# Five raw slots in place of four for the loaded feature pairs of a two-side network kernel

## The chip, the cores and the metric

The kernel runs on one core of one Trainium2 chip. The time is that of one execution on the device, in microseconds (us), as the median of repeated runs. The profile is that of one further execution, with a span (first to last instruction) and a time of its own.

## The reference

Two batches of 512 rows with 5120 features go through the same first layer; what comes out is joined, and three small layers follow:

```python
out1 = white_features @ w_in.T + b_in          # 512x5120 @ 5120x256
out2 = black_features @ w_in.T + b_in
x = clip(concatenate([out1, out2], axis=1), 0, 1)
x = clip(x @ w_h1.T + b_h1, 0, 1)              # 512 -> 32
x = clip(x @ w_h2.T + b_h2, 0, 1)              # 32 -> 32
return x @ w_out.T + b_out                     # 32 -> 1
```

Nearly all the work is the first layer, a product over 5120 features, in float32.

## The kernel before

**Data.** The host lays weights, white and black features side by side: 5120 rows (one per feature) of 256 + 512 + 512 columns. A tile is 128 rows, a pair is two tiles, and the 5120 features are 20 pairs, numbered 0 to 19. A pair in SBUF is 128 partitions x 2560 float32 (1280 KB) and lies in a raw slot, `raw0` to `raw3`.

**Split.** Each float32 is split into a high part, rounded to float32r, and a low part, the rest: `hi` by ScalarE (ACT, line 248), `lo` by VectorE (DVE, lines 321 and 351). TensorE (PE) multiplies hi by hi, hi by lo and lo by hi, and adds all of it up in PSUM. The parts lie in six slots of their own, `hi0` to `hi5` and `lo0` to `lo5`. A row of the profile such as `x_acc<-hi,lo` names the features' part first and the weights' part second.

**Kinds of pairs.** `KINDS = "PPPPSPSPSPSPSPSPSPSP"`. A pair of kind P is multiplied plainly (line 454, 24 matmuls). A pair of kind S takes Strassen's seven products (line 507, 21 matmuls: each product for the three combinations of parts): DVE first makes sums of blocks of the raw pair (lines 366 to 383), ACT takes their high part (lines 294, 296), DVE their low part (line 395); "plain" in names (`plain_hi`, `plain_lo`) are the blocks that are used without a sum.

**Low part of the weights by DMA.** For the P pairs from 5 on and the S pairs from 8 on (`by_dma`, 14 pairs) the low part of the weights isn't made by DVE. ACT writes minus the raw weights into `lo` (line 255, `negated_weights`), and GpSimd (POOL) issues a DMA which adds the high part of the same weights to them, rounded on the way, from DRAM (line 444, 256 KB); it is called an accumulation here. TensorE waits for its landing (`weights_landed`) only where it comes to the products with the weights' low part.

**Queues.** SyncE (SP) issues all loads of pairs but a third of the first tile on one DMA queue (q1 in the profile): pairs 0 to 3 by tiles, pair 4 in two halves (lines 229, 230), and each pair from 5 on in one DMA (line 232). Ahead of each load from pair 4 on, SP waits until the pair that lay in the slot has had its low part taken, which is DVE's last reading of it. POOL's accumulations go through another queue (q0). SP is in order: a load that waits holds back all behind it. What orders the work on PE, ACT and DVE is the order in which the code is written, with semaphores between them; `loads(p)` is the count that a pair's semaphore must have reached.

Of the kernel before, what the change touches and what calls it, by code (L numbers as in the profile page):

```python
# [10 lines left out]

P = 128
TC = 2
RAW_SLOTS = 4
PART_SLOTS = 6


# [13 lines left out]
KINDS = "PPPPSPSPSPSPSPSPSPSP"  # L31
# [16 lines left out]
def build(nc, features, params, bias_rows, out):  # L48
    n_features, width = features.shape
    batch = out.shape[0]  # L50
    pairs, pair_width = n_features // (P * TC), width * TC
# [26 lines left out]
    EARLY = 2  # L78
    strassen = [p for p in range(pairs) if KINDS[p] == "S"]
    first_s, last_s = strassen[0], strassen[-1]  # L80
    final = last_s + 1
    assert first_s == RAW_SLOTS and final == pairs - 1 and KINDS[last_s - 1] == "P"

    BANKS = (2, 0, 3, 1)
    part_slots, taken = [], 0
# [8 lines left out]
    def tiles_split(p, t):  # L94
        return TC * KINDS[EARLY:p].count("P") + t + 1
# [11 lines left out]
    for kind in "PS":  # L107
        same = [p for p in by_dma if KINDS[p] == kind]
        for p, q in zip(same, same[2:]):
            assert slots_free_at[q] > p  # L110

    def loads(p):
        return 16 * (p // RAW_SLOTS)

    pair_dram = features.rearrange("(c p t) n -> c p (t n)", p=P, t=TC)
    out_dram = out.rearrange("(j n) o -> j (n o)", j=quarters)
# [1 line left out]
    with ExitStack() as ctx:  # L118
        def sb(name, shape, dt):
            return ctx.enter_context(nc.sbuf_tensor(name, shape, dt))  # L120
# [4 lines left out]
        def sem(name):  # L125
            return ctx.enter_context(nc.semaphore(name))

        raw = [sb(f"raw{s}", [P, pair_width], F32) for s in range(RAW_SLOTS)]
        hi = [sb(f"hi{s}", [P, pair_width], F32R) for s in range(PART_SLOTS)]
# [25 lines left out]
        HALF_BANK = slice(0, P // 2)  # L155

        first_loaded = [sem(f"first_loaded{i}") for i in range(len(FIRST_PARTS))]
        tile_loaded = [sem(f"tile_loaded{n}") for n in range(1, RAW_SLOTS * TC)]
        pair_loaded = [sem(f"pair_loaded{s}") for s in range(RAW_SLOTS)]
        weights_negated = sem("weights_negated")  # L160
        weights_lo = {kind: [sem(f"weights_lo_{kind}{n}") for n in range(2)] for kind in "PS"}
# [6 lines left out]
        early_lo = sem("early_lo")  # L168
        hi_ready = sem("hi_ready")
        lo_ready = sem("lo_ready")  # L170
# [4 lines left out]
        plain_lo = sem("plain_lo")  # L175
# [29 lines left out]
        def weights(tensor):  # L205
            return tensor[:, :].rearrange("p (t n) -> p t n", t=TC)[:, :, W]

        def at(t, cols):
            return slice(t * width + cols.start, t * width + cols.stop)

        @block.sync
        def _(sp):
            for part in (0, 2):
                cols = FIRST_PARTS[part]
                sp.dma_start(raw[0][:, cols], pair_dram[0, :, cols]).then_inc(first_loaded[part], 16)
            for n in range(1, RAW_SLOTS * TC):
                p, t = divmod(n, TC)
                sp.dma_start(raw[p][:, at(t, ALL)], pair_dram[p, :, at(t, ALL)]).then_inc(tile_loaded[n - 1], 16)

            for p in range(RAW_SLOTS, pairs):  # L220
                s = p % RAW_SLOTS
                if p - RAW_SLOTS < EARLY:
                    sp.wait_ge(early_lo, 2 * ((p - RAW_SLOTS) * TC + 1))
                elif KINDS[p - RAW_SLOTS] == "P":
                    sp.wait_ge(lo_ready, tiles_split(p - RAW_SLOTS, TC - 1))
                else:
                    sp.wait_ge(plain_lo, 2 * strassen.index(p - RAW_SLOTS) + 2)
                if p == first_s:
                    sp.dma_start(raw[s][:, at(0, ALL)], pair_dram[p, :, at(0, ALL)]).then_inc(half_loaded, 16)
                    sp.dma_start(raw[s][:, at(1, ALL)], pair_dram[p, :, at(1, ALL)]).then_inc(pair_loaded[s], 16)  # L230
                else:
                    sp.dma_start(raw[s][:, :], pair_dram[p]).then_inc(pair_loaded[s], 16)

            sp.dma_start(par[:, :], params).then_inc(params_loaded, 16)
            sp.dma_start(h1_bias[:, :], bias_rows[0, 0:P].rearrange("(p c) -> p c", c=1)).then_inc(biases_loaded, 16)
            sp.dma_start(h2_bias[:, :], bias_rows[0, P:2 * P].rearrange("(p c) -> p c", c=1)).then_inc(biases_loaded, 16)
            sp.dma_start(y_bias[:, :], bias_rows[0, 2 * P:2 * P + quarters].rearrange("(p c) -> p c", c=1)).then_inc(biases_loaded, 16)

            sp.wait_ge(y_ready, 2)
            sp.dma_start(out_dram, y[:, :]).then_inc(y_stored, 16)  # L240
            sp.wait_ge(y_stored, 16)

        @block.scalar
        def _(act):
            act.dma_start(raw[0][:, WHITE_1], pair_dram[0, :, WHITE_1]).then_inc(first_loaded[1], 16)

            def high_part(s, r, cols, signal):
                act.activation(hi[s][:, cols], raw[r][:, cols], ACT.Copy).then_inc(signal, 1)  # L248

            def negated_weights(p):  # L250
                s, r = part_slots[p][0], p % RAW_SLOTS
                act.wait_ge(pair_loaded[r], loads(p))
                if slots_free_at[p]:
                    act.wait_ge(pairs_used, slots_free_at[p])
                act.activation(weights(lo[s]), weights(raw[r]), ACT.Copy, scale=-1.0).then_inc(weights_negated, 1)  # L255

            for part, cols in enumerate((WHITE_0, WHITE_1, BLACK)):
                act.wait_ge(first_loaded[part], 16)
                high_part(0, 0, cols, first_hi)

            for n in range(1, EARLY * TC):
                p, t = divmod(n, TC)
                act.wait_ge(tile_loaded[n - 1], 16)
                for cols in HALVES:
                    high_part(part_slots[p][0], p, at(t, cols), early_hi)

            for p in range(EARLY, pairs):
                r = p % RAW_SLOTS
                if p == first_s:
                    act.wait_ge(half_loaded, 16)  # L270
                    for cols in PLAIN_0:
                        high_part(part_slots[p][0], r, cols, half_hi)
                if p >= RAW_SLOTS:
                    act.wait_ge(pair_loaded[r], loads(p))
                if slots_free_at[p] and p not in by_dma:
                    act.wait_ge(pairs_used, slots_free_at[p])
                if KINDS[p] == "P":
                    for t in range(TC):
                        if p < RAW_SLOTS:
                            act.wait_ge(tile_loaded[p * TC + t - 1], 16)  # L280
                        high_part(part_slots[p][0], r, at(t, ALL), hi_ready)
                else:
                    plain, summed = part_slots[p]
                    made = 5 * strassen.index(p) + 1
                    if p == first_s:
                        act.activation(hi[plain][:, PLAIN_1], raw[r][:, PLAIN_1], ACT.Copy).then_inc(plain_hi, 2)
                    else:
                        for cols in PLAIN:
                            high_part(plain, r, cols, plain_hi)

                    if p != first_s:
                        negated_weights(p + 1)
                    act.wait_ge(sums_made, made + 3)
                    act.activation(hi[summed][:, 0:D2.stop], sums[:, 0:D2.stop], ACT.Copy).then_inc(sums_hi, 1)  # L294
                    act.wait_ge(sums_made, made + 5)
                    act.activation(hi[summed][:, D2.stop:D4.stop], sums[:, D2.stop:D4.stop], ACT.Copy).then_inc(sums_hi, 1)  # L296
                    if p == first_s:
                        negated_weights(p + 1)
                    elif p != last_s:
                        negated_weights(p + 2)  # L300

            act.wait_ge(last_plain_used, 1)
            act.activation(q1_copy, q1[:, :], ACT.Copy).then_inc(q1_copied, 1)

            act.wait_ge(biases_loaded, 48)
            act.wait_ge(q1_copied, 1)
            act.activation(h1_acc[:, 0:P], zeros, ACT.Identity, bias=h1_bias[:, :]).then_inc(h1_preset, 1)
            act.wait_ge(joined_sums, 2)
            act.activation(h2_acc[0][:, HALF_BANK], zeros[:, HALF_BANK], ACT.Identity,
                           bias=h2_bias[:, :]).then_inc(h2_preset, 1)  # L310
            act.wait_ge(joined_sums, 4)
            act.activation(h2_acc[1][:, HALF_BANK], zeros[:, HALF_BANK], ACT.Identity,
                           bias=h2_bias[:, :]).then_inc(h2_preset, 1)
            act.wait_ge(y_summed, 1)
            act.activation(y[:, COLUMN_HALVES[0]], y_acc[0][0:quarters, HALF_BANK], ACT.Identity,
                           bias=y_bias[:, :]).then_inc(y_ready, 1)
# [347 lines left out]
```

## Time and profile before

| | |
|---|---|
| median of 3 runs | 116.93 us |
| the three runs | 115.15, 116.93, 117.58 us |
| the profiled execution: its time, its span | 115.09 us, 113.3 us |
| TensorE busy, share of the span | 110.0 us, 97% |
| VectorE busy | 102.3 us, 90% |
| ScalarE busy | 73.9 us, 65% |
| granted clock of TensorE | 1.0 throughout |
| read from HBM | 30.02 MB, 265 GB/s over the span |

Outside the span lie 1.8 us of the profiled execution's time. That execution took about as long as the shortest of the three runs. The page gives busy time by engine and in 40 slices; the timeline gives the instructions in order, with the idle time ahead of each and what ended it; the DMA view gives for each issue the time from its start on the issuing engine to its landing, and for each queue how much of 16 engines' time its packets took.

### The profile page before, as it was taken

How to read it: one execution, taken by the hardware profiler on the slowest of the kernel's cores; microseconds unless marked ns; L12 is line 12 of the kernel's file. 1: busy time of each engine (PE TensorE's matmuls, PEld its weight loads, DVE VectorE, ACT ScalarE, POOL GpSimd, SP SyncE). 2: the span in 40 equal slices, each digit the busy share in tenths (PEclk: the TensorE clock that was granted, in tenths of full speed). 3: DMA queues.
4: the chain of work that ended last, by engine and by line, in shares of the span. 5: the costliest groups of instructions: out<-in, count | busy, mean ns of one | idle time of the engine just before them, and what ended most of it. 6: DMA issues, size and time to landing. Idle time of an engine off the chain costs nothing.

```text
span 113.3 us, 1341 instructions
## 1 busy us (share of the span) xinstructions
PE 110.0 (97%) x508; PEld 88.5 (78%) x508; DVE 102.3 (90%) x110; ACT 73.9 (65%) x82; POOL 15.5 (14%) x18
## 2 busy tenths in 40 slices
PE   7999999999999999999999999999999999999982
PEld 2488888888888888888888888888888888888851
DVE  0566899999999999999999999999999999999972
ACT  4448876499749928992994699199559919631101
POOL 0000000004123030303023030303303030000000
PEclk9999999999999999999999999999999999999999
DMA  2999999999999997999999999999999915000000
GB/s 61 411 369 410 416 425 439 414 427 423 379 353 287 308 268 222 254 351 326 350 284 319 328 286 302 312 294 281 393 325 348 160 16 81 0 0 0 0 6 1
DMA packets 8150, 30.11 MB, mean 266 GB/s; under 512 B 972, under 2 KB 4816, under 8 KB 6224
## 3 DMA queue, kind: packets, MB, share of 16 engines
q1 hardware_dynamic: 4192, 26.22, 61.2%
q0 software_dynamic: 3808, 3.67, 20.9%
q10 hardware_dynamic: 144, 0.13, 0.5%
q8 instruction: 4, 0.07, 0.2%
q14 instruction: 2, 0.02, 0.0%
HBM read 30.02 MB, written 0.00 MB: 265 GB/s over the span
## 4 chain that ended last, share of the span: by engine, by line
PE 94%; DMA 3%; DVE 1%; ACT 0%; issue 0%
PE x_acc L454 58%; PE q L507 19%; PE x_acc L507 14%; DMA raw<-features 3%; PE q L608 1%; ACT hi L248 0%; PE q L621 0%; DVE h_act L431 0%; PE q L625 0%; DVE y L437 0%; PE x_acc L625 0%; DVE h_act L434 0%
## 5 line engine op out<-in xcount | busy, mean ns | idle before, releaser
L248 ACT ACTIVATE hi<-raw 128x1280 fp32r<-128x1280 f32 (+5 forms) x45 | 43.2, 1019 | 5.3 <-DMA raw<-features 5.3
L321 DVE TENSOR_TENSOR lo<-raw,hi 128x512 fp32r<-128x512 f32 (+6 forms) x32 | 30.2, 979 | 2.7 <-ACT hi L248 2.3
L454 PE MATMUL x_acc<-lo,hi 128*128 128x512 f32 x96 | 28.0, 389 | 0.0
L454 PE MATMUL x_acc<-hi 128*128 128x512 f32 (+1 forms) x98 | 26.4, 386 | 0.2 <-ACT hi L248 0.2
L444 POOL DMA_DIRECT2D lo<-features x14 | 15.4, 1097 | 76.5 <-ACT lo L255 76.5
L454 PE MATMUL x_acc<-hi,lo 128*128 128x512 f32 x96 | 25.9, 389 | 0.0
L395 DVE TENSOR_TENSOR lo<-sums,hi 128x2560 fp32r<-128x2560 f32 x8 | 22.6, 2820 | 0.2 <-ACT hi L296 0.2
L294 ACT ACTIVATE hi<-sums 128x1280 fp32r<-128x1280 f32 x8 | 10.2, 1276 | 18.7 <-DVE sums L379 18.7
L454 PEld LDWEIGHTS x_acc<-hi 128*128 128x128 f32 x98 | 18.2, 188 | 4.1 <-DVE hi L325 0.4
L454 PEld LDWEIGHTS x_acc<-lo,hi 128*128 128x128 f32 x96 | 17.9, 188 | 3.9 <-DVE lo L321 0.2
L454 PEld LDWEIGHTS x_acc<-hi,lo 128*128 128x128 f32 x96 | 18.0, 188 | 3.7
L351 DVE TENSOR_TENSOR lo<-raw,hi 128x2048 fp32r<-128x2048 f32 x7 | 16.0, 2291 | 0.2
L507 PE MATMUL q<-lo,hi 128*128 128x512 f32 x32 | 10.2, 389 | 0.0
L507 PE MATMUL q<-hi,lo 128*128 128x512 f32 x32 | 10.2, 389 | 0.0
L296 ACT ACTIVATE hi<-sums 128x1280 fp32r<-128x1280 f32 x8 | 10.1, 1258 | 0.0
L507 PE MATMUL q<-hi 128*128 128x512 f32 x32 | 9.8, 389 | 0.0
L255 ACT ACTIVATE lo<-raw 128x512 fp32r<-128x512 f32 x14 | 8.6, 616 | 0.1
L375 DVE TENSOR_TENSOR sums<-raw 128x1024 f32<-128x1024 f32 x7 | 8.5, 1219 | 0.0
L507 PE MATMUL x_acc<-lo,hi 128*128 128x512 f32 x24 | 8.2, 389 | 0.0
L507 PE MATMUL x_acc<-hi,lo 128*128 128x512 f32 x24 | 8.2, 389 | 0.0
L507 PE MATMUL x_acc<-hi 128*128 128x512 f32 x24 | 8.0, 389 | 0.0
L507 PEld LDWEIGHTS q<-hi,lo 128*128 128x128 f32 x32 | 6.0, 188 | 1.3
(43 smaller groups left out, 68.6 us busy)
## 6 DMA issues: line engine op xcount, KB each, us to landing
raw<-features SPq DMA_DIRECT2D x15, 1280.0 KB, 8.5
raw<-features SPq DMA_DIRECT2D x9, 640.0 KB, 9.4
lo<-features POOLq DMA_DIRECT2D x14, 256.0 KB, 10.6
raw<-features SPq DMA_DIRECT2D x2, 256.0 KB, 3.5
par<-params SPq DMA_DIRECT2D x1, 131.0 KB, 8.4
raw<-features ACTq DMA_DIRECT2D x1, 128.0 KB, 3.2
h_bias<-bias_rows SPq DMA_DIRECT2D x2, 0.5 KB
y_bias<-bias_rows SPq DMA_DIRECT2D x1, 0.0 KB
```

The source lines that it names most:

```text
L248: act.activation(hi[s][:, cols], raw[r][:, cols], ACT.Copy).then_inc(signal, 1)
L255: act.activation(weights(lo[s]), weights(raw[r]), ACT.Copy, scale=-1.0).then_inc(weights_negated, 1)
L294: act.activation(hi[summed][:, 0:D2.stop], sums[:, 0:D2.stop], ACT.Copy).then_inc(sums_hi, 1)
L296: act.activation(hi[summed][:, D2.stop:D4.stop], sums[:, D2.stop:D4.stop], ACT.Copy).then_inc(sums_hi, 1)
L321: dve.tensor_tensor(lo[s][:, cols], raw[r][:, cols], hi[s][:, cols].bitcast(F32), ALU.subtract).then_inc(signal, n)
L351: dve.tensor_tensor(features_of(lo[s]), features_of(raw[r]), features_of(hi[s]).bitcast(F32), ALU.subtract).then_inc(lo_ready, TC)
L375: dve.tensor_tensor(by_half[:, :, D1], b11_b22, b12_twice, ALU.add).then_inc(sums_made, 1)
L395: dve.tensor_tensor(lo[summed][:, :], sums[:, :], hi[summed][:, :].bitcast(F32), ALU.subtract).then_inc(sums_lo, 1)
L444: pool.dma_start(weights(lo[part_slots[p][0]]), pair_dram[p].rearrange("p (t n) -> p t n", t=TC)[:, :, W].bitcast(F32R), accum_op=ALU.add) ...
L454: return pe.matmul(x_acc[b][:, cols], w_part[s][:, at(t, slice(half * P, (half + 1) * P))], x_part[s][:, at(t, x_cols)], start=start, stop ...
L507: return pe.matmul(bank[:, :], w_part[w_slot][:, w], x_part[x_slot][:, x], start=start, stop=stop, skip_group_check=True)
L608: last = pe.matmul(h1_acc[j * units:(j + 1) * units, 0:P], par[:, b * units:(b + 1) * units], x_act[:, b, j * quarter:(j + 1) * quarter], ...
```

## The change

There is a fifth raw slot. Pairs 0 to 3 are still loaded by tiles and 4 is still the first S pair, for which the number 4 gets a name of its own (`IN_TILES`). The load of pair p waits for pair p-5 in place of p-4, and for nothing where there is no such pair (pair 4). Pairs lie in slot p mod 5; the instructions of PE, ACT, DVE and POOL stay what they were, in the same order.

```diff
-RAW_SLOTS = 4
+RAW_SLOTS = 5
+
+IN_TILES = 4
...
     def loads(p):
-        return 16 * (p // RAW_SLOTS)
+        return 16 * ((p - IN_TILES) // RAW_SLOTS + 1)
...
-            for p in range(RAW_SLOTS, pairs):
+            for p in range(IN_TILES, pairs):
                 s = p % RAW_SLOTS
-                if p - RAW_SLOTS < EARLY:
-                    sp.wait_ge(early_lo, 2 * ((p - RAW_SLOTS) * TC + 1))
-                elif KINDS[p - RAW_SLOTS] == "P":
-                    sp.wait_ge(lo_ready, tiles_split(p - RAW_SLOTS, TC - 1))
-                else:
-                    sp.wait_ge(plain_lo, 2 * strassen.index(p - RAW_SLOTS) + 2)
+
+                had = p - RAW_SLOTS
+                if 0 <= had < EARLY:
+                    sp.wait_ge(early_lo, 2 * (had * TC + 1))
+                elif had >= 0 and KINDS[had] == "P":
+                    sp.wait_ge(lo_ready, tiles_split(had, TC - 1))
+                elif had >= 0:
+                    sp.wait_ge(plain_lo, 2 * strassen.index(had) + 2)
```

On SP's queue, from the two halves of pair 4 on, before (a name such as `raw1` is the slot, the semaphore in brackets is the one waited for):

```order
L229 DMA raw0<-features 128x1280 [waits early_lo]
L230 DMA raw0<-features 128x1280
L232 DMA raw1<-features 128x2560 [waits early_lo]
L232 DMA raw2<-features 128x2560 [waits lo_ready]
L232 DMA raw3<-features 128x2560 [waits lo_ready]
L232 DMA raw0<-features 128x2560 [waits plain_lo]
L232 DMA raw1<-features 128x2560 [waits lo_ready]
```

and of the change, for the same pairs 4 to 9:

```order
L234 DMA raw4<-features 128x1280
L235 DMA raw4<-features 128x1280
L237 DMA raw0<-features 128x2560 [waits early_lo]
L237 DMA raw1<-features 128x2560 [waits early_lo]
L237 DMA raw2<-features 128x2560 [waits lo_ready]
L237 DMA raw3<-features 128x2560 [waits lo_ready]
L237 DMA raw4<-features 128x2560 [waits plain_lo]
```

Pair 4's halves wait for nothing now, and each later load stands behind the wait that the load of the pair ahead of it had: pair 8 behind `lo_ready` of pair 3, pair 9 behind `plain_lo` of pair 4.

On ACT the instructions around pair 5's and pair 7's negated weights (line 255, `lo<-raw`) and the high parts between them read, before:

```order
L255 ACTIVATE lo0<-raw1 128x2x256 [waits pairs_used,pair_loaded1]
L248 ACTIVATE hi0<-raw1 128x1280 [waits pair_loaded1]
L248 ACTIVATE hi0<-raw1 128x1280
L248 ACTIVATE hi1<-raw2 128x128 [waits pairs_used,pair_loaded2]
L248 ACTIVATE hi1<-raw2 128x1792
L255 ACTIVATE lo3<-raw3 128x2x256 [waits pairs_used,pair_loaded3]
```

and of the change:

```order
L260 ACTIVATE lo0<-raw0 128x2x256 [waits pairs_used,pair_loaded0]
L253 ACTIVATE hi0<-raw0 128x1280 [waits pair_loaded0]
L253 ACTIVATE hi0<-raw0 128x1280
L253 ACTIVATE hi1<-raw1 128x128 [waits pairs_used,pair_loaded1]
L253 ACTIVATE hi1<-raw1 128x1792
L260 ACTIVATE lo3<-raw2 128x2x256 [waits pairs_used,pair_loaded2]
```

Only the raw slots and their semaphores have other numbers; nothing is moved on ACT.

## Rows read from the trace of the kernel before

**Rows 1.** The page: busy time by engine, and the last rows of its slices.

```profile
PE 110.0 (97%) x508; PEld 88.5 (78%) x508; DVE 102.3 (90%) x110; ACT 73.9 (65%) x82; POOL 15.5 (14%) x18
...
PEclk9999999999999999999999999999999999999999
```

**Rows 2.** Waits, whole span: engine, line, releaser: us in total, times, longest.

```profile
ACT hi L294 <- DVE sums L379: 18.7, 8, 2.7
...
ACT hi L248 <- DMA raw<-features: 5.3, 9, 1.7
...
PE x_acc L454 <- ACT hi L248: 0.2, 1, 0.2
```

**Rows 3.** The page: DMA queues, and the issues with KB and us to landing.

```profile
q0 software_dynamic: 3808, 3.67, 20.9%
...
raw<-features SPq DMA_DIRECT2D x15, 1280.0 KB, 8.5
...
lo<-features POOLq DMA_DIRECT2D x14, 256.0 KB, 10.6
```

**Rows 4.** Timeline of SyncE's queue: start, us, loads of pairs 4, 7, 8, 9, 11, 19.

```profile
8.83 0.33 SPq L229 DMA_DIRECT2D raw<-features  x1
...
19.50 0.33 SPq L232 DMA_DIRECT2D raw<-features  x1
...
25.04 0.33 SPq L232 DMA_DIRECT2D raw<-features  x1
...
30.38 0.33 SPq L232 DMA_DIRECT2D raw<-features  x1
...
40.72 0.33 SPq L232 DMA_DIRECT2D raw<-features  x1
...
81.00 0.33 SPq L232 DMA_DIRECT2D raw<-features  x1
```

**Rows 5.** Busy time of the engines by stretch; last: clock, DMA share, GB/s.

```profile
20.00:30.00 10.00, 10.00 (x45) 8.28 (x45) 9.68 (x12) 8.38 (x9) 1.22 (x1) 1.00 1.01 424
...
50.00:80.00 30.00, 30.00 (x134) 24.86 (x133) 29.65 (x28) 22.68 (x25) 6.52 (x6) 1.00 1.06 312
```

**Rows 6.** DMA issues of 25 to 26.1 us: the load of pair 8, pair 5's accumulation.

```profile
raw<-features SPq DMA_DIRECT2D x1, 1280.0 KB, 8.3
...
lo<-features POOLq DMA_DIRECT2D x1, 256.0 KB, 8.2
```

**Rows 7.** DMA queues in 31 to 32 us: packets, MB, share of 16 engines.

```profile
q0 software_dynamic: 157, 0.16, 98.0%
...
q1 hardware_dynamic: 15, 0.10, 27.6%
```

**Rows 8.** DMA issues of 40 to 41 us: pair 11's load, pair 9's accumulation.

```profile
raw<-features SPq DMA_DIRECT2D x1, 1280.0 KB, 9.4
...
lo<-features POOLq DMA_DIRECT2D x1, 256.0 KB, 13.6
```

**Rows 9.** DMA issue of 45.5 to 46.5 us: pair 10's accumulation.

```profile
lo<-features POOLq DMA_DIRECT2D x1, 256.0 KB, 12.3
```

**Rows 10.** Timelines: start, us, engine, line, op; [idle before <-releaser].

```profile
8.78 1.37 ACT L248 ACTIVATE hi<-raw 128x768 fp32r<-128x768 f32 x2 [1.04 <-DMA raw<-features]
...
10.32 1.07 PE L454 MATMUL x_acc<-hi 128*128 128x512 f32 x4
...
25.98 1.22 POOL L444 DMA_DIRECT2D lo<-features  x1 [25.54 <-ACT lo L255]
...
35.02 1.98 PE L454 MATMUL x_acc<-hi,lo 128*128 128x512 f32 x8
...
40.60 1.09 POOL L444 DMA_DIRECT2D lo<-features  x1 [3.55 <-ACT lo L255]
...
50.17 0.63 ACT L255 ACTIVATE lo<-raw 128x512 fp32r<-128x512 f32 x1
...
55.42 0.61 PE L454 MATMUL x_acc<-hi,lo 128*128 128x512 f32 x2
```

More of the change, by code:

```diff
@@ L81, in build @@
     final = last_s + 1
-    assert first_s == RAW_SLOTS and final == pairs - 1 and KINDS[last_s - 1] == "P"
+    assert first_s == IN_TILES and final == pairs - 1 and KINDS[last_s - 1] == "P"
     BANKS = (2, 0, 3, 1)
@@ L157, in build @@
         first_loaded = [sem(f"first_loaded{i}") for i in range(len(FIRST_PARTS))]
-        tile_loaded = [sem(f"tile_loaded{n}") for n in range(1, RAW_SLOTS * TC)]
+        tile_loaded = [sem(f"tile_loaded{n}") for n in range(1, IN_TILES * TC)]
         pair_loaded = [sem(f"pair_loaded{s}") for s in range(RAW_SLOTS)]
@@ L215, in _ @@
                 sp.dma_start(raw[0][:, cols], pair_dram[0, :, cols]).then_inc(first_loaded[part], 16)
-            for n in range(1, RAW_SLOTS * TC):
+            for n in range(1, IN_TILES * TC):
                 p, t = divmod(n, TC)
                 sp.dma_start(raw[p][:, at(t, ALL)], pair_dram[p, :, at(t, ALL)]).then_inc(tile_loaded[n - 1], 16)
-            for p in range(RAW_SLOTS, pairs):
+            for p in range(IN_TILES, pairs):
                 s = p % RAW_SLOTS
-                if p - RAW_SLOTS < EARLY:
-                    sp.wait_ge(early_lo, 2 * ((p - RAW_SLOTS) * TC + 1))
-                elif KINDS[p - RAW_SLOTS] == "P":
-                    sp.wait_ge(lo_ready, tiles_split(p - RAW_SLOTS, TC - 1))
-                else:
-                    sp.wait_ge(plain_lo, 2 * strassen.index(p - RAW_SLOTS) + 2)
+                had = p - RAW_SLOTS
[5 more added lines that the diff above has]
+                    sp.wait_ge(plain_lo, 2 * strassen.index(had) + 2)
                 if p == first_s:
@@ L272, in _ @@
                         high_part(part_slots[p][0], r, cols, half_hi)
-                if p >= RAW_SLOTS:
+                if p >= IN_TILES:
                     act.wait_ge(pair_loaded[r], loads(p))
@@ L278, in _ @@
                     for t in range(TC):
-                        if p < RAW_SLOTS:
+                        if p < IN_TILES:
                             act.wait_ge(tile_loaded[p * TC + t - 1], 16)
```

## The prediction

> **What bounds the kernel now.** I read the page first. TensorE is busy for 110.0 of the 113.3 us at a granted clock of 1.0 in every slice [rows 1]. The waits say the same from the other side: TensorE's only wait inside the first layer is one of 0.2 us, for ScalarE near the start, while the long waits belong to ScalarE, 18.7 us in 8 waits for the sums that VectorE makes, and 5.3 us in 9 waits for loads [rows 2]. In this execution the end is set by TensorE's matmuls in a row, and what loads do matters only where it makes TensorE wait.
>
> The second view is the timeline, read for how close each supplier comes to that. TensorE comes to the same place of a P pair every two pairs: pair 5's products with the weights' low part start at 35.02 us, pair 9's at 55.42 [rows 10], so a pair takes it (55.42 - 35.02) / 4 = 5.10 us. Loads follow at nearly the same pace: from pair 11's to pair 19's, (81.00 - 40.72) / 8 = 5.04 us each [rows 4].
>
> The third view is that of the DMA engines. They are full: share 1.01 at 424 GB/s in 20 to 30 us, 1.06 at 312 GB/s in 50 to 80 [rows 5]. A share over 1 says that transfers of both queues overlapped. A pair of 1.31 MB at 424 GB/s is 3.1 us of all engines. The 14 accumulations took 20.9% of the span [rows 3], that is 0.209 x 113.3 / 14 = 1.7 us each. A pair therefore needs 4.8 us of the DMA engines in each 5.10 us of TensorE. They are the second bound, 6% behind the first.
>
> **The margins.** Three places are thin, each the difference of a landing and of its use.
> - Pair 5's accumulation: issued at 25.98 us [rows 10], 8.2 us to landing [rows 6], landed at 34.18; TensorE needs it at 35.02 and has 0.84 us.
> - Pair 9's: issued at 40.60, 13.6 us to landing [rows 8], landed at 54.20; needed at 55.42 [rows 10], 1.2 us.
> - Pair 11's load: issued at 40.72 [rows 4], 9.4 us to landing [rows 8], landed at 50.12; ScalarE takes it at 50.17 [rows 10], 0.05 us. Behind that stands ScalarE's next wait for sums, of which there are 8 with 2.3 us on average [rows 2], so that a load may come some 2 us late before VectorE feels it; the accumulation issued after it is late at once, however.
>
> **The change, part by part.**
>
> *Pair 4's two halves* lose their wait (8.83 us) [rows 4] and go out behind the seven tiles. What they could gain is an earlier landing. The queue is in order and the engines already full, so the halves still land behind the tiles: 0. What they could cost is the tiles ahead. If transfers of one queue shared the engines, the tile that ScalarE splits at 8.78 us would come late; TensorE's matmuls of pair 1 start at 10.32 [rows 10], and ScalarE's two halves of 0.69 us each leave 10.32 - 8.78 - 0.69 = 0.85 us. I take 0, with up to 1 us as the other end.
>
> *Loads of pairs 5 to 8.* Pair 8's load moves from 25.04 to 19.50 us, since it now stands where pair 7's stood [rows 4]. In 20 to 30 us the engines move 424 GB/s without a gap [rows 5]. More work queued behind full engines lands no sooner: 0 for the path. The accumulation of pair 5 starts in that stretch too, as before.
>
> *Loads of pairs 9 to 19* go out one pair, about 5 us, earlier: pair 9's at 25.04 in place of 30.38 us. This is the first place where the queue is longer than it was. ScalarE and VectorE gain no instruction from it, since after pair 4 they wait for each other and not for loads [rows 2], and VectorE is busy for 29.65 of 30 us in 50 to 80 [rows 5]. The margin of pair 11's load grows from 0.05 us towards 5. In the profiled execution that is worth 0, because TensorE didn't wait there. In a slower one it takes a late load away.
>
> *The accumulations* are what pays, if anything does. Before, in 31 to 32 us, their queue took 98.0% of the engines' time and the loads' 27.6% [rows 7]: between pair 8's load and pair 9's, issued only at 30.38, the accumulation had the engines nearly to itself. In the changed kernel pair 9's load already stands in the queue at that moment. What that costs depends on how an engine shares itself between its two queues, and the trace bounds it. The lower bound is that it stays at 8.2 us to landing: pair 8's load, issued at 25.04 with 8.3 us to landing [rows 6], was still under way until 33.3 and held some of the engines all through the accumulation, and yet the accumulation landed 0.84 us behind it. The upper bound is the longest row, 13.6 us, or the next, 12.3 us for pair 10 [rows 8, 9], where loads were close behind each other. With these, pair 5's accumulation would land at 25.98 + 12.3 = 38.3 to 25.98 + 13.6 = 39.6, and TensorE would wait 3.3 to 4.6 us at 35.02.
>
> I take the lower bound. An accumulation that had to share fairly, transfer by transfer, with a queue that is never empty could not have finished 0.84 us behind pair 8's load on the slowest engine; it looks as if an engine serves one queue's share of a whole DMA and then the other's. If so, an accumulation waits behind one load's part at most (3.1 us) and then needs its own 1.7 us, with any number of loads queued behind: nothing changes for it.
>
> The Trainium skill, DMA: Bandwidth & Descriptors, section "Queues, rings and completion order", says that a DMA engine goes round its queues and takes a whole packet, typically 9 to 17 descriptors, from one before it turns to the next. By that rule the sum below stands; by turns of single descriptors it would be the second rival's. The stretch of 31 to 32 us [rows 7] agrees with the rule without proving it.
>
> *The small loads* behind SP's last pair go out 5 us earlier and are needed by nobody until the first layer ends: 0.
>
> **Sum.** Against the profiled execution's own 115.09 us (span 113.3 and 1.8 around it): 0 + 0 + 0 + 0 = 115.1 us. The median of the three runs is 116.93, that is 1.84 us more, and the third run 2.5 more, which no row of this execution explains. What can differ between executions is how late DMAs land, and there are two kinds of thin margin of like size, loads and accumulations. The change widens the first and not the second. So I take half of the 1.84 us away: 115.09 + 0.92 = **116.0 us**, 0.8% below the median.
>
> **Rivals.**
> - *Nothing moves at all.* The excess of the usual run lies with the accumulations or outside the kernel, and the median stays at 116.9. For it: the wider margin is one that ScalarE's slack of some 2 us partly covered already. Against it: nothing.
> - *Accumulations starve, slower.* Mechanism and place as above: at 35.02 us TensorE waits 3.3 to 4.6 us for pair 5's weights. The profiled time would be 118.4 to 119.7, and with the 1.84 us of the usual run up to 121.5; likeliest about 119.5. It decides from 0.84 us of additional lateness. For it: margins of 0.84 and 1.2 us, and accumulations that grew from 8.2 to 13.6 us once both queues ran close. It is paid about once, for TensorE then runs late against DMAs that keep their pace; the queue ahead is at most one pair longer, 3.1 us of DMA work, which the 0.3 us free per pair repay slowly. Against it: what the accumulation did behind load 8 [rows 6, 7].
> - *Late loads were all of it.* The usual run falls to the matmuls' own time, 115.1, or 1.6% below the median; with a median that itself moves by 1% (the three runs span 2.1%) it could show as over 2% faster, about 114.5. It can't be faster than TensorE's row of matmuls allows.
> - *The start suffers*: up to 1 us, 117 to 118, within 2%.
> - *The change doesn't do what it says*: only if a load waited behind something else on SP. The loads are alone on that queue and each has one wait, so I give it nothing.
>
> **How the numbers follow.** A change of under 2% is about what a measurement of this kernel can't tell from none. Chances: the forecast (115.1 to 116.5) 0.37, nothing moves (116.5 to 117.5) 0.22, starved accumulations 0.28, of which 0.03 stay under 119.3, fully late loads 0.09, of which 0.06 come out over 2% faster, the start 0.04, of which 0.01 is over 2%. That gives faster 0.06, same 0.68, slower 0.26. The range runs from 114.8, below the matmuls' own time by what two medians differ, to 119.6: above it lies about half of the starved case, 0.13, and below it some 0.04. The likeliest case's own range is 115.1 to 116.5.
>
> **What would show it.** Right: no wait of TensorE in the first layer but one near the start; pair 5's accumulation still 8 to 9 us to landing; load 8 landed at about 33 us; later loads with over 8.5 us to landing, since they queue for longer, but none that ScalarE waits for. Wrong: a wait of TensorE at about 35 us behind the weights' low part, accumulations of 12 us and more from the first one on, or waits of ScalarE for tiles in the first 15 us that are longer than 5.3 us in all.

## The result and the profile after

| | before | changed |
|---|---|---|
| runs first timed together | 115.15, 116.93, 117.58, 120.09, 120.44, 120.07 us | 119.47, 119.53, 118.11, 118.07, 119.38, 120.97 us |
| median of these | 118.82 us | 119.42 us |
| profiled execution: time, span | 115.09, 113.3 us | 119.47, 117.6 us |

Ratio 1.026, with a 95% interval of 1.018 to 1.034: slower, though whether by more than 2% the interval leaves open. I had forecast 116.0 us and a small gain. The kernel before spreads widely, and why it does turned out to be half of the answer; where a ratio is given here, runs well above a kernel's fastest are left out of it.

TensorE's waits in the changed kernel (engine, line, releaser: us in total, times, longest) answer to [rows 2]:

```profile
PEld x_acc L459 <- DMA lo<-features: 3.0, 1, 3.0
...
PE x_acc L459 <- DMA lo<-features: 2.6, 1, 2.6
...
PE x_acc L459 <- ACT hi L253: 1.6, 2, 1.2
```

There was one of 0.2 us; now there are two places (PE is the matmuls' wait, PEld that of the weight loads ahead of them). In TensorE's timeline (start, us, then what; [idle before <-releaser]):

```profile
8.90 1.25 PE L459 MATMUL x_acc<-hi 128*128 128x512 f32 x4 [1.17 <-ACT hi L253]
...
39.28 2.11 PE L459 MATMUL x_acc<-hi,lo 128*128 128x512 f32 x8 [2.55 <-DMA lo<-features]
```

The second is pair 5's products with the weights' low part, at 39.28 us where [rows 10] have 35.02. Of these 4.26 us, 1.5 had come in by the start of pair 5 (31.40 before, 32.94 now), 1.3 of them at the second tile (7.60 before, 8.90 now), and 2.7 came at pair 5, where TensorE stood idle for 2.55. Together they are the 4.3 us between the spans, so after pair 5 nothing more is lost. The DMA issues of that pair, of 25 to 26 us for the load (pair 9's now) and 26 to 27 us for the accumulation, with KB and us to landing:

```profile
raw<-features SPq DMA_DIRECT2D x1, 1280.0 KB, 11.4
lo<-features POOLq DMA_DIRECT2D x1, 256.0 KB, 12.5
```

The accumulation took 12.5 us in place of 8.2 [rows 6]. What it met in the engines stands in the queues' rows (packets, MB, share of 16 engines) for 31 to 32 us, which answer to [rows 7], and for 34 to 35 us:

```profile
q1 hardware_dynamic: 41, 0.34, 82.6%
q0 software_dynamic: 32, 0.03, 20.2%
...
q1 hardware_dynamic: 40, 0.34, 83.3%
q0 software_dynamic: 41, 0.04, 25.9%
```

Before, the accumulations' queue moved 157 packets in that microsecond and the loads' 15. Now it is 32 against 41, later 41 against 40: one transfer of each queue in turn. A load's transfer is a row of 10240 bytes, the accumulation's is one of 1024.

### The profile page after: what moved, and what is told of

Same layout as the page of the kernel before. It is cut to its first block, busy times and chain, and to the rows that moved or that the text cites. A ratio compares the mean times of both kernels' runs of the same rounds, so it can differ in the third digit from the quotient of the medians.

```text
span 117.6 us, 1341 instructions
## 1 busy us (share of the span) xinstructions
PE 110.2 (94%) x508; PEld 88.2 (75%) x508; DVE 102.4 (87%) x110; ACT 74.9 (64%) x82; POOL 15.5 (13%) x18
## 4 chain that ended last, share of the span: by engine, by line
PE 64%; DMA 21%; DVE 5%; SPq 4%; ACT 3%; issue 1%; ACTq 0%
PE x_acc L459 34%; PE q L512 16%; PE x_acc L512 12%; DMA lo<-features 11%; DMA raw<-features 10%; SPq L221 3%; DVE lo L326 2%; ACT hi L253 1%; PE q L613 1%; ACT hi L301 1%; ACT hi L299 1%; DVE sums L384 1%; SPq L218 1%; DVE sums L382 1%; DVE sums L371 1%
## 5 line engine op out<-in xcount | busy, mean ns | idle before, releaser
L512 PEld LDWEIGHTS q<-hi 128*128 128x128 f32 x32 | 6.0, 188 | 1.2
```

Of the source, the lines that this page charges most:

```text
L512: return pe.matmul(bank[:, :], w_part[w_slot][:, w], x_part[x_slot][:, x], start=start, stop=stop, skip_group_check=True)
```

## The experiments

In all of them "before" is the kernel before, run beside them on the same chip. That makes 49 further runs of it: 13 beside the first four experiments, 7 beside the next four, 29 beside the last four.

**Is it the change, or an execution?** The kernel before, unchanged:

> The kernel before, unchanged, looked at once more. Theory A (the fifth slot keeps the load queue full, so that pair 5's accumulation is served at half the pace): TensorE has no wait at pair 5's low weights, the accumulation lands within 9 us of its issue, 115.1 to 117.6 us. Rival B (what the profile of the changed kernel shows is how any execution looks on another chip or day: a late second tile at the start, a late accumulation): this look too has a wait of 2 us or more at pair 5, or 1 us or more at the second tile, and its time is 118 to 120.5 us.

Measured: 116.93, 118.52, 119.96, 119.08 us, against 115.02 to 120.65 for the 13 runs of the same kernel beside it; the ratio came out as 1.028 (1.012 to 1.044) for no change at all. A ratio of that size from so few runs isn't proof here. The profiled execution (116.93 us) had the late second tile, and no wait at pair 5:

```profile
9.34 1.24 PE L454 MATMUL x_acc<-hi 128*128 128x512 f32 x4 [0.97 <-ACT hi L248]
```

So the 1.3 us at the start are an execution's luck, and not the change's: SyncE's seven tile issues took 4.47 us from start to end in this profile and 4.53 in the changed kernel's, against 3.29 in the first profile of the kernel before and 3.38 to 3.63 in those of the three five-slot kernels that ran beside this one.

The changed kernel, unchanged:

> The changed kernel, unchanged. Theory A: every execution has the wait at pair 5, 2 us or more, no run below 117.5 us, while the kernel before beside it has runs at 115.0 to 115.6. Rival B (the two differ by the luck of an execution): runs at 115.0 to 116 here too, and a profile without the wait is possible.

Measured: 119.62, 117.84, 119.97, 120.01 us. With the six above, ten runs, none under 117.84. The kernel before had 29 of its 49 under 117. The profiled execution (119.62 us) had the wait of 2.9 us at pair 5 again, without a late start (span 117.8 us):

```profile
37.94 3.54 PE L459 MATMUL x_acc<-hi,lo 128*128 128x512 f32 x8 [2.88 <-DMA lo<-features]
```

and behind it, in the busy times by stretch (granted clock third from the end), something of its own:

```profile
35.00:38.00 3.00, 0.12 (x2) 0.06 (x1) 3.00 (x2) 3.00 (x5) 1.09 (x1) 1.00 1.01 369
38.00:40.00 2.00, 2.00 (x5) 1.56 (x6) 2.00 (x2) 1.53 (x1) 0.00 (x0) 0.56 1.10 312
40.00:42.00 2.00, 2.00 (x7) 1.58 (x6) 1.97 (x4) 0.42 (x1) 0.00 (x0) 0.59 1.13 412
42.00:44.00 2.00, 2.00 (x11) 1.65 (x10) 1.97 (x4) 1.42 (x3) 1.09 (x1) 1.00 1.12 280
```

After the idle stretch TensorE's clock was granted at half, 1.2 in place of 2.4 GHz, for most of 4 us. That is 2 x 0.44 + 2 x 0.41 = 1.7 us lost on top of the 2.9: 113.3 + 2.9 + 1.7 = 117.9, and the span is 117.8.

The kernel before, profiled once more, this time in a bad execution:

> The kernel before once more, for the row of an execution that isn't its best. Theory A: if the look is at 117 us or more, it has either a late tile at the start or a wait for pair 5's accumulation, in which one or a few of its 16 parts landed after 35 us and the others by 33; never all 16 late as in the changed kernel.

Measured: 120.28 and 116.65 us; the profile is of the first, span 118.5 us. It has the very wait:

```profile
38.56 2.94 PE L454 MATMUL x_acc<-hi,lo 128*128 128x512 f32 x8 [3.12 <-DMA lo<-features]
```

with 12.7 us to the accumulation's landing. Its queues in 31 to 32 us, in 33 to 34 and in 34 to 35:

```profile
q0 software_dynamic: 166, 0.16, 103.3%
q1 hardware_dynamic: 15, 0.09, 23.5%
...
q1 hardware_dynamic: 42, 0.42, 101.1%
q0 software_dynamic: 3, 0.00, 1.9%
...
q1 hardware_dynamic: 37, 0.38, 99.9%
q0 software_dynamic: 2, 0.00, 1.3%
```

Nearly all of the accumulation went through in its gap, as in [rows 7], and then two or three packets trickled out in each microsecond. The trace's landing events of the 16 parts say the rest: fifteen by 33.2 us, one at 38.5. In the changed kernel's first profile all sixteen landed between 38.3 and 39.2.

Here, too, half clock followed the wait (busy times by stretch, the clock third from the end):

```profile
40.00:42.00 2.00, 2.00 (x6) 1.59 (x5) 2.00 (x3) 0.40 (x1) 0.00 (x0) 0.50 1.24 286
42.00:44.00 2.00, 2.00 (x8) 1.54 (x8) 1.93 (x4) 1.34 (x2) 1.09 (x1) 0.75 0.75 229
```

With 0.90 in 38 to 40 us that is 2 x (0.10 + 0.50 + 0.25) = 1.7 us lost, and 113.3 + 3.1 + 1.7 = 118.1 of the 118.5 us.

**Undo the cost and keep the slot.** Pair 5's weights without an accumulation, in the kernel with five slots:

> Five slots, but the low part of pair 5's weights is made by VectorE (two subtractions that are 256 columns wider, some 0.6 us more of VectorE in all) in place of the negation on ScalarE and the accumulation. Theory A: the wait of 2.6 to 3.0 us at about 36 us goes, no accumulation is as near its use (the next, pair 7's, has some 6 us), and the profiled time falls by 2 to 3 us to 116.5 to 117.5. If VectorE's margin is thinner than the 0.6 us, short waits of TensorE for VectorE take up to 0.6 us of it back. Rival B: the time stays at 119 to 119.5 us, since it comes from the start and from spread.

```diff
-    by_dma = [p for p in range(first_s, pairs) if KINDS[p] == "P" or p in strassen[2:]]
+    by_dma = [p for p in range(first_s + 2, pairs) if KINDS[p] == "P" or p in strassen[2:]]
...
-                    if p == first_s:
-                        negated_weights(p + 1)
-                    elif p != last_s:
+                    if p != first_s and p != last_s:
                         negated_weights(p + 2)
```

Measured: median 115.87 us of ten, lowest 115.35 (before beside it 115.02); ratio to before 1.002 (0.998 to 1.006). No wait of TensorE at pair 5 or for any accumulation. The whole loss hangs on this one accumulation. Two of the ten runs were at 118.14 and 119.24; they have no profile, and what they waited for is open.

The same edit with four slots:

> The kernel before with pair 5's low weights made by VectorE, no accumulation for it. Theory A: the lowest time stays at 115.0 to 115.4, since no wait was there in the best executions, and there are fewer runs at 117 to 120 us. If VectorE's 0.6 us more shows, 115.5 to 116.

Measured: 115.86, 117.70, 116.08, 115.81 us, before beside it 114.91 to 119.85. No wait for an accumulation in the profile. The lowest is 0.9 us above the lowest of before beside it, where VectorE's wider subtractions were priced at 0.6 us; with five slots the same edit's lowest lay 0.3 above. One run of four was high, too few to say how often.

**Hold the loads back from pair 9 on.**

> Five slots for pairs 4 to 8 alone: from pair 9 on each load waits for the pair four places back again, so that the queue of loads runs empty at about 31 us as before. Theory A: pair 5's accumulation lands 8 to 9 us after its issue in place of 12.3, no wait of TensorE there, 115 to 117 us. Rival B: no difference to the changed kernel, 119 to 119.5. If the earlier issue of pair 4's halves is what makes the second tile late, a wait of some 1.2 us at 8 us stays here too.

```diff
-                had = p - RAW_SLOTS
+                had = p - RAW_SLOTS if p < 9 else p - 4
```

Measured: 118.91, 117.94, 115.62, 120.55 us. The expectation of a cure was met by one run and missed by the profiled one (118.91), which has the wait, 2.8 us, with the picture of the bad execution of before: fifteen parts landed by 33.4 us, one at 38.8; its load of pair 8 had landed on the slowest engine at 34.3 us, on the next at 32.4. This supports the theory from its other side. With pair 9's load held back, the starving no longer hits all 16 engines, only one that lags; the queue was cured, the laggard not. Four runs don't say how often.

To be last isn't enough to starve, however. In the two good profiles of the kernel before, the last part of load 8 landed 3.0 and 3.1 us after load 9 was issued, and the accumulation's last part 0.8 and 1.0 us behind it. In the bad one and in this experiment's, load 8's last part came 3.9 us after that issue, and the accumulation's 4.4 and 4.5 us behind. It fits that load 9 was at the late engine already in these two and not yet in the other two, but that is argued, and what happens between 3.1 and 3.9 us no run shows.

**The size of a turn.** Halves by rows:

> Five slots, and each load from pair 5 on goes out as two DMAs of 64 partitions each, with contiguous runs of the same 10240 bytes. If an engine takes turns between its two queues transfer by transfer of such a run (theory A1), nothing changes: pair 5's accumulation lands some 12 us after its issue, 119 to 119.5 us. If it takes a whole DMA's part at a turn (A2), the turn is halved, and the accumulation lands 1.5 us earlier or more, with the wait down to 1 us or less.

```diff
-                    sp.dma_start(raw[s][:, :], pair_dram[p]).then_inc(pair_loaded[s], 16)
+                    for h in (slice(0, P // 2), slice(P // 2, P)):
+                        sp.dma_start(raw[s][h, :], pair_dram[p, h]).then_inc(pair_loaded[s], 16)
```

(`loads(p)` counts 32 for such a pair, here and below.) Measured: 153.57 to 155.90 us. Both theories missed, since the edit changed more than it was meant to (busy times by stretch):

```profile
20.00:30.00 10.00, 10.00 (x46) 8.29 (x45) 7.84 (x9) 6.08 (x6) 1.22 (x1) 1.00 1.04 226
...
50.00:80.00 30.00, 22.32 (x85) 17.54 (x84) 22.83 (x21) 16.54 (x17) 4.35 (x4) 0.90 1.04 229
```

Loads to 64 partitions move at 226 GB/s where [rows 5] have 424, with the engines at share 1.04. That makes DMA the bound and says nothing on turns.

Halves by tiles, over all 128 partitions:

> Five slots, and each load from pair 5 on goes out as two DMAs of one tile each, over all 128 partitions, in runs of 5120 bytes in place of 10240. Theory A (while loads are queued on an engine, it gives the accumulation one run of 1024 bytes, 0.10 us, for each run of a load): 16 runs now take 16 x (0.20 + 0.10) = 4.8 us in place of 16 x (0.39 + 0.10) = 7.9 us, pair 5's accumulation lands about 9.5 us after its issue in place of 12.3, the wait at pair 5 is 0 to 0.6 us, and the profiled time is 115.5 to 117 us. Rival A3 (the engines share by DMA or by bytes, and load 9 simply comes first): the wait stays at 2.5 us or more, 118 to 119.5.

```diff
-                    sp.dma_start(raw[s][:, :], pair_dram[p]).then_inc(pair_loaded[s], 16)
+                    for t in range(TC):
+                        sp.dma_start(raw[s][:, at(t, ALL)], pair_dram[p, :, at(t, ALL)]).then_inc(pair_loaded[s], 16)
```

Measured: 115.65, 115.22, 115.75, 115.58 us (before beside it 114.91 to 119.85), 9.4 us to the landing of pair 5's accumulation, no wait there. In five rounds more:

> Five slots with loads by tile once more, in five rounds against the kernel before, since it looked steadier than either: all runs at 115.2 to 116, while the kernel before spreads from 115 to 120; in the ratio of undisturbed runs no gain, 0.995 to 1.005, and in the medians of all runs 1 to 2%.

Measured: 115.14 to 116.59 us, median 115.38 of 12, none above 116.6. Before, beside it: median 115.82 of 29, up to 120.46, 11 of them above 117. Ratio 1.000 (0.997 to 1.003). The medians of all differ by 0.4%, less than the 1 to 2% expected, as before's median fell among its good runs. The queues of the halves in 31 to 32 us, still one to one, now with rows of 5120 bytes:

```profile
q1 hardware_dynamic: 68, 0.29, 75.7%
q0 software_dynamic: 63, 0.06, 39.8%
```

The loads of pairs 8 and 9 alone by tiles:

> Five slots, and only the loads of pairs 8 and 9 go out by tile, in runs of 5120 bytes; all others stay at 10240. Theory A (it is the loads in service while pair 5's accumulation is, from 31 us on, that price it): as with all loads halved, it lands about 9.5 us after its issue, no wait of TensorE above 0.6 us there, 115.2 to 116.5 us. Rival (the gain of halved runs comes from the later pairs or from the engines as a whole): the wait of 2.5 us or more is back, 118 us or more.

```diff
+                elif p in (8, 9):
+                    for t in range(TC):
+                        sp.dma_start(raw[s][:, at(t, ALL)], pair_dram[p, :, at(t, ALL)]).then_inc(pair_loaded[s], 16)
                 else:
                     sp.dma_start(raw[s][:, :], pair_dram[p]).then_inc(pair_loaded[s], 16)
```

Measured: median 115.34 us of ten (115.22 to 116.52), 9.4 us to landing, no wait for an accumulation; ratio to before 0.999 (0.996 to 1.003). It is the loads in service from 31 us on that set the accumulation's price, and no others.

Quarters, in rows of 2560 bytes:

> Five slots, and each load from pair 5 on goes out as four DMAs of 640 columns, in runs of 2560 bytes. Theory A: 16 turns of (0.10 + 0.10) us are 3.2 us, so that the accumulations land 8 to 8.5 us after their issue, shorter than with halves, 115.2 to 116 us. If the runs have a fixed cost that now shows, the engines fall behind TensorE's 5.10 us a pair, ScalarE waits for loads, and the time is 117 us or more.

```diff
+                    step = pair_width // 4
+                    for c in range(4):
+                        cols = slice(c * step, (c + 1) * step)
+                        sp.dma_start(raw[s][:, cols], pair_dram[p, :, cols]).then_inc(pair_loaded[s], 16)
```

Measured: median 115.72 us of ten, ratio 1.002 (0.999 to 1.005), 8.0 us to landing. Ahead of its negations ScalarE waited 2.1 us for loads, in 2 waits, more than with halves (0.4 and 0.9 us in one wait): more DMAs are not free. The dose, for pair 5's accumulation:

| row of the loads beside it | 16 turns, as expected | us to landing |
|---|---|---|
| 10240 bytes (changed kernel, two profiles) | 7.9 us | 12.5, 12.2 |
| 5120 bytes (three profiles) | 4.8 us | 9.4, 9.4, 9.4 |
| 2560 bytes | 3.2 us | 8.0 |

The steps, 3.1 and 1.6 us by the sum, are 3.0 and 1.4 us. What is left over the turns, 4.3 to 4.8 us, is about the time before the accumulation's first transfer, which started 4.3 to 4.5 us after the issue in these profiles.

The edit by tiles with four slots:

> The kernel before with the same halving of the runs of its loads. Theory A: an engine that lags delays pair 5's accumulation by less, so that fewer executions have the wait: the lowest time stays at 115.0 to 115.5, and the median of the undisturbed ones comes down to it. Rival: twice as many DMAs cost fixed time on the engines, which are full, and the time rises by 1 us or more.

Measured: 115.50, 115.92, 116.39, 118.80 us. The profile has one engine late again (fifteen parts by 33.6 us, one at 35.2), but by 1.6 us and not by 5, and TensorE's weight load waited 0.5 us. The fixed cost of 1 us or more doesn't show: the lowest is 0.6 us above the lowest of before beside it. Halving turns shortens the starving. One of four runs was high with four slots and none of sixteen with five, which is too few to call the fifth slot steadier.

## Why the prediction was wrong

**The bound** (TensorE's row of matmuls, DMA engines 6% behind) was right. The experiments' kernels whose profile was free of the wait came back to 115.1 to 115.8 us in their fastest runs.

**The loads of pairs 4 to 8: 0** held for the loads. Load 8, issued at 20.25 us in place of 25.04, landed at 33.3 us in both. The first tiles weren't late by the change: the late second tile is in the kernel before as well.

**The accumulations** are the step that failed. I had the place, pair 5's weights at 35.02 us, and both ends: 8.2 us to landing or 12.3 to 13.6. I took the low end and put 0 in the sum; it was 12.5 and 12.2, TensorE waited 2.6 and 2.9 us, and the starved rival, with a chance of 0.28, was the case. Its wait of 3.3 to 4.6 us was still too long, and that its 119.5 us was met (119.47 and 119.62 in the two profiled executions) is luck: a late start of 1.3 us made up the sum in the first, half clock of 1.7 us in the second, and it named neither. The reason I gave was a misreading. That load 8 was under way until 33.3 us and the accumulation landed 0.84 us behind it is told by landings, and a landing is that of the last of 16 engines; I took it for the state of them all. Twelve of the sixteen had finished load 8 by 31.7 us, and they took the accumulation in one go, in a gap that closed when pair 9's load came [rows 4, 7]. The fifth slot removed the gap by issuing that load at 25.78 us in place of 30.38. What looked like idle luxury with four slots, a queue of loads that runs dry between pairs, was what kept the first accumulations fast: 8.2, 8.4 and 8.7 us for pairs 5, 7 and 8 before, and then 13.6 for pair 9.

**The sharing** was put the wrong way, too. I inferred that an engine serves one DMA's part and then the other's, and cited the Trainium skill, DMA: Bandwidth & Descriptors, "Queues, rings and completion order", by which an engine takes a whole packet of typically 9 to 17 descriptors before it turns. Here the measurement decides against that: 41 packets against 40 in a microsecond, and landings whose differences follow 16 x (one load row + 0.10 us). Between these two queues the turn is one transfer. The stretch that I took as agreeing [rows 7] couldn't tell, as it had 15 packets of loads in it. And turns of one transfer do fit the 0.84 us that I held against them. An estimate: the accumulation's first transfer started at 30.4 us, so that an engine busy with load 8 until 33.3 gave it some 6 turns of 0.49 us; the other 10 rows at 0.10 us each end at 34.3, and it landed at 34.15.

**The usual run's excess.** I gave half of the 1.84 us to late loads and let the change cure it. The parts of the excess that were seen are a late second tile (about 1 us, no fault of either kernel), the same accumulation starving on a single lagging engine (3.1 us), and 1.7 us of half clock behind that. The clocks of the 20 runs above 117 us, of the 49, fit: the 12 of 118.86 us and more have 0.981 to 0.986 over their span, where 1.7 us of half clock in 118 is 0.986, and the 8 below have 0.998 to 1.0. Six of the changed kernel's ten runs have 0.981 to 0.986 as well. So the change didn't cure the spread; it made its larger part the rule. That a late load behind pair 3 ever cost the kernel before anything was seen in none of its three profiles.

**Paid once** was right: after pair 5 the spans differ by nothing more. The next accumulations were later still, 13.7 us to landing for pair 7's in the first profile and 16.6 for pair 8's in the second, but those had 4.6 and 2.5 us in hand when TensorE came to them, itself late by then.

## What to carry to other kernels

Deeper prefetch behind a DMA queue that is already full brings no data sooner; ask instead who else uses the engines in the gaps it closes. A small, late and urgent transfer beside a deep queue of bulk loads costs about (its transfers per engine) x (one bulk transfer + one of its own) behind its first transfer, so bound its price by the size of the bulk rows, and halve those before anything else. And when a kernel's runs spread by 4%, profile a bad execution too: its wait named the mechanism that the change was about to make permanent.

## What the runs showed of the hardware

- The two DMA queues, SyncE's and GpSimd's, were served transfer for transfer: 41 to 32 and 40 to 41 packets in a microsecond with rows of 10240 and 1024 bytes, 68 to 63 with 5120 and 1024.
- GpSimd's accumulation started its first transfer 4.4 us after its issue in the first profile of either kernel, and 3.9 us after it in the second of the kernel before.
- A DMA from DRAM to 64 partitions moved 226 GB/s, the same rows to 128 partitions 424 GB/s.
- Rows of 5120 and 2560 bytes cost the engines nothing that the times show (115.4 and 115.7 us).
- TensorE's granted clock fell after an idle stretch of 2.88 us in one profile (0.56 and 0.59 of full in the 4 us behind it) and after 3.12 us in another (down to 0.50), and cost 1.7 us each time; after 2.55 and 2.82 us in two others it stayed at 1.0.
- The last of a load's 16 parts landed 0.9 us behind the one before it in one profile and 2.0 us behind in another, for no reason that the trace shows, and a DMA has landed when its last part has.
